# Turning the route rows two experts later in the dense half of a mixture-of-experts block

## What was changed

The number of the expert (counted from 0) in which the route rows of the first block's dense half are turned goes from 3 to 5. The copy to routeT, the bias sum and its addition to X follow in the expert behind it, so they go from 4 to 6. The instructions themselves stay as they are. In the seventh expert (number 6) the bias sum now stands behind the first group of slots, which uses bank 6 too.

```diff
-        ROUTE_AT = {(1, 0): 3, (1, 1): 1, (2, 0): 1, (2, 1): 4}
+        ROUTE_AT = {(1, 0): 5, (1, 1): 1, (2, 0): 1, (2, 1): 4}
```

## The computation

```python
h = x @ W_in + b_in
t = h.reshape(B * S, -1)
logits = t @ W_gate + b_gate
probs = jax.nn.softmax(logits, axis=-1)
topv, topi = jax.lax.top_k(probs, TOP_K)
topv = topv / jnp.sum(topv, axis=-1, keepdims=True)
route = jnp.zeros_like(probs).at[jnp.arange(t.shape[0])[:, None], topi].set(topv)
mid = jax.nn.relu(jnp.einsum('nd,edh->neh', t, W1) + b1)
eout = jnp.einsum('neh,ehd->ned', mid, W2) + b2
moe_out = jnp.einsum('ne,ned->nd', route, eout)
out = moe_out.reshape(B, S, -1) @ W_out + b_out
```

## Where the time went without the edit

| | before |
|---|---|
| median of 3 runs | 272.5 us (271.82 to 285.44) |
| the profiled execution's own time | 273.38 us |
| its span, slowest core | 271.6 us (cores 267.0 to 271.6) |
| TensorE busy (matmuls) | 241.2 us, 89% |
| VectorE busy | 218.7 us, 81% |
| ScalarE busy | 171.6 us, 63% |
| GpSimd busy | 106.7 us, 39% |
| mean granted clock of TensorE, slowest core | 0.956 |

### Its profile

How to read it: one execution, slowest core, us unless ns; L and a number is a source line. 1 busy time by engine, 2 the same in 40 slices (tenths; PEclk the granted TensorE clock), 3 DMA queues, 4 the chain that set the end, 5 groups by cost and what they waited for, 6 DMA issues and landing times.

```text
span 271.6 us, 7655 instructions; the slowest of 8 cores (267.0 to 271.6 us)
## 1 busy us (share of the span) xinstructions
PE 241.2 (89%) x2993; PEld 191.2 (70%) x2993; DVE 218.7 (81%) x623; ACT 171.6 (63%) x331; POOL 106.7 (39%) x132
## 2 busy tenths in 40 slices
PE   8799947999997989569697998599999999999995
PEld 4577717777797978447476665366777768989995
DVE  4949795489998786799979879957778947988975
ACT  1587972599935567313465383246676879979981
POOL 6013078459524543337372581566643300500000
PEclk9999995999999999957999999869999999999999
DMA  5678631160000101200000000000000000000000
GB/s 142 172 224 251 186 116 39 52 137 2 4 4 29 33 30 33 77 30 2 0 2 2 1 2 0 2 0 2 4 2 4 2 0 2 2 0 5 22 0 22
DMA packets 7045, 11.14 MB, mean 41 GB/s; under 512 B 826, under 2 KB 4794, under 8 KB 7010
## 3 DMA queue, kind: packets, MB, share of 16 engines
q1 hardware_dynamic: 6242, 9.08, 12.2%
q0 software_dynamic: 768, 1.58, 1.7%
HBM read 7.81 MB, written 2.84 MB: 39 GB/s over the span
## 4 chain that ended last, share of the span: by engine, by line
PE 66%; DVE 23%; ACT 3%; issue 3%; DMA 2%; SPq 1%; another core or an unknown queue 1%; DVEq 0%; ACTq 0%
PE PS L1764 7%; PE PS L660 5%; PE PS L662 5%; PE PS L663 5%; PE PS L622 4%; PE PS L624 4%; PE PS L623 4%; PE PS L1747 4%; DVE shared L1903 4%; PE PS L1744 4%; PE PS L1708 3%; PE PS L426 2%; DVE stage_km L1483 2%; DMA par<-p 2%; DVE mid_lo L885 2%
## 5 line engine op out<-in xcount | busy, mean ns | idle before, releaser
L1793 ACT ACTIVATE PT<-PS 128x512 f32<-128x512 f32 x80 | 45.1, 596 | 41.3 <-PE PS L1744 23.4
L770 ACT ACTIVATE shared<-PS,par 128x256 f32<-128x256 f32 (+1 forms) x96 | 50.4, 562 | 7.1 <-PE PS L624 4.2
L885 DVE TENSOR_TENSOR mid_lo<-shared,mid_hi 128x512 bf16<-128x512 f32 (+1 forms) x64 | 47.5, 756 | 7.7 <-ACT mid_hi L777 3.0
L660 PE MATMUL PS<-weights,mid_hi 128*128 128x128 bf16 x248 | 45.1, 225 | 0.2
L662 PE MATMUL PS<-weights,mid_hi 128*128 128x128 bf16 x248 | 45.2, 225 | 0.0
L663 PE MATMUL PS<-weights,mid_lo 128*128 128x128 bf16 x248 | 45.1, 225 | 0.0
L622 PE MATMUL PS<-t_hi,weights 128*128 128x256 bf16 (+1 forms) x92 | 28.1, 305 | 1.0 <-ACT shared L770 0.7
L624 PE MATMUL PS<-t_hi,weights 128*128 128x256 bf16 (+1 forms) x92 | 28.1, 305 | 0.0
L623 PE MATMUL PS<-t_lo,weights 128*128 128x256 bf16 (+1 forms) x92 | 28.1, 305 | 0.0
L1764 PE MATMUL PS<-PT,vaug 128*32 128x128 f32 x640 | 27.0, 289 | 0.0
L660 PEld LDWEIGHTS PS<-weights,mid_hi 128*128 128x128 bf16 x248 | 25.0, 101 | 1.7 <-issue 0.7
(11 more groups left out here) (292 smaller groups left out, 666.6 us busy)
## 6 DMA issues: line engine op xcount, KB each, us to landing
stage_km<-w SPq DMA_DIRECT2D x6, 512.0 KB, 5.2
stage_km<-w SPq DMA_DIRECT2D x4, 256.0 KB, 4.9
slots_d<-shared SPq DMA_DIRECT2D x1, 975.0 KB, 6.8
par<-p SPq DMA_DIRECT2D x1, 904.5 KB, 6.0
shared<-slots_d SPq DMA_DIRECT2D x3, 260.0 KB, 3.7
X<-x SPq DMA_DIRECT2D x2, 256.0 KB, 3.2
h<-pairs_d SPq DMA_DIRECT2D x2, 256.0 KB, 3.1
pairs_d<-shared POOLq DMA_INDIRECT x15
```

The source lines that it names most:

```text
L660: pe.matmul(o, m_h, w2_hi[:, e, ht, :], start=(ht == 0 and t == 0), stop=False, skip_group_check=True)
L770: act.activation(units_of(n, c, q, ht, ht + 1)[:, 0, :], bank[ht][:, 0:width], ACT.Relu, bias=b1[:, HT * e + ht:HT * e + ht + 1]).then_inc ...
L885: dve.tensor_tensor(lo, units, hi, ALU.subtract).then_inc(f["lo_dve"], 1)
L1793: act.activation(PT[:, i % RING, :, :], bank[4 + i % 2].rearrange("p (j q) -> p j q", j=4), ACT.Exp).then_inc(a["exp_done"], 1)
```

## Measured

New time over old: 1.0144, so slower.

The kernel became slower, by 0.8 to 2.1%: the time is 1.0144 times that of before, 95% interval 1.008 to 1.0208 (275.87 us against 271.82 us for the fastest of each). Some executions of either kernel had cores at a lower clock and took longer, so that the medians of all four, 277.4 us after and 278.97 us before, stand the other way round; the ratios and readings here leave such executions and cores out.

A forecast was written before the change was run, and what follows sets the result against it. In the first block's dense half, TensorE, ScalarE and VectorE hand each expert on to one another; 6.7 us saved less 0.6 and 1.5 leaves 4.6, giving 267.5 us, 8 in 10 between 264.5 and 271.5.

The forecast's parts named there:

- The 6.7 us of the early down product: Fourth expert: without the route rows ahead, the third down product ends near 41.0 in place of about 47.7, 6.7 us earlier.
- The bank 6 wait of 1.5 us: Seventh expert: the bias sum needs bank 6 behind the first group of slots; TensorE stands still some 1.5 us.
- counter-case near 273.5 us: Dense half: TensorE, fed in quarters, still loses its clock; bank 6 wait grows to 2.4 us, lowering it again; near 273.5.
- In the sixth expert the route rows wait again for VectorE's reading of a fold, about 0.6 us: Sixth expert of the first block's dense half: a returning cost of about 0.6 us ahead of the route rows.
- The shift should pass to the end: Behind the dense half: the 4.6 us gain reaches the kernel's end, since later stages only follow on.

## Review

### Why the prediction was wrong

**The time.** The forecast was 267.5 us, a gain of 4.6 us made of 6.7 saved, 0.6 and 1.5 paid back. The kernel came out 1.4% slower (275.87 us against 271.82 us, ratio 1.0144, interval 1.008 to 1.0208). The stage in question runs from VectorE's product for the chosen slots (about 35 us) to ScalarE's first rectification of the block stage; on cores 4 to 7, which set the time, it took 41.68 us before and 44.10 after.

**The main cause** is the new place of the bias sum behind the first group of slots, which holds bank 6: TensorE stands idle for 2.1 to 2.8 us on every core, and its clock then falls, so that the two groups of slots lie 10.12 us apart on core 7 in place of 5.71. With the bias sum in the free bank 7 and all else as in the changed kernel, the stage was 4.2 us shorter on cores 4 to 7 (40.32 us against 44.49 on the same chip), and the slowdown became a gain, ratio 0.9888 (0.9838 to 0.9938). With the bias sum alone moved, the route rows left where they were, the stage was 3.9 to 4.9 us longer on the four cores that can be compared.

**A second cost of about the same size** falls on cores 4 to 7 alone: TensorE's semaphore updates reached the other engines up to 4.6 us late while GpSimd's indirect scatters ran. Neither cost alone undoes the gain. With the first one gone the stage on these cores was 1.4 us shorter than before; with the second one gone from both kernels, 1.3 us shorter; with both there, it was 2.4 us longer.

**The 6.7 us of the early down product: right.** The forecast had the third down product end 6.7 us earlier once the route rows no longer stood ahead of it. The fold behind it began at 41.27 us on core 7 after the change and at 47.78 before, 6.5 us earlier, and ScalarE copied that fold at 42.42 in place of 49.91. On core 3 the copy of the seventh expert's fold came 13.4 us behind the slots product after, 19.3 before, 5.9 us earlier. The mean granted clock rose from 0.89 to 1.00 over 36.68 to 42.18 us and from 0.57 to 1.00 over 42.18 to 48.73.

**The bank 6 wait of 1.5 us: mis-sized.** The step "now TensorE would stand still for some 1.5 us of it" took part of the wait as covered by other products and put no price on the clock behind it. The wait measured 2.1 to 2.5 us on cores 4 to 7 and 2.8 on cores 0 to 3. Then, on core 7, the bias sum and the up products took 4.7 us (68.01 to about 72.7), for which the rows at full clock give 0.55 and 2.59 us, 1.6 us more. The bias sum itself, moved in here from the fifth expert, is the rest of the 4.4 us. In all the term is some 4.2 us and not 1.5. The prediction named a wait that grows to its full 2.4 us and a clock that falls behind it, but only in its counter-case near 273.5 us, outside its range, and there together with an early clock that stays low, which it did not.

**"In the sixth expert the route rows wait again for VectorE's reading of a fold, about 0.6 us": wrong on every core.** On cores 0 to 3 there was no such wait. On cores 4 to 7 it was 3.1 to 3.5 us, for a reason no step had: the held-back updates. On core 7 ScalarE got the fold at 53.22, where TensorE's records end it at 48.60. The kernel before had this too, by 0.4 to 1.8 us at the fold, and paid little for it; its wait of 5.50 us had kept TensorE behind. With the scatters replaced by plain transfers the hold-up was gone on all four cores.

**"The shift should pass to the end": not contradicted.** Core 7 needed 194.4 us from the block stage's first rectification to its end before, 193.0 after. There was only no gain left to pass on.

### What to carry to other kernels

When work is moved later on an engine, look up what its bank holds at the new place and when its reader in order lets go; a wait that up products filled before was paid in full here (2.1 to 2.8 us), as nothing of TensorE's own stood ahead of it, and the half clock behind it cost 1.6 us more on core 7. Ask also whether a free bank is at hand: moving the bias sum from bank 6 to bank 7 turned this loss into a gain. And a stall that is removed lets the engine run into whatever it was kept behind; compare all cores, by die, before a gain on one core is taken for the kernel's.

### What the runs showed of the hardware

TensorE's updates of semaphores can come several us after its records: on cores 4 to 7 alone, between about 47 and 55 us, those of one fold and four up products arrived within 0.2 us of each other, the fold's up to 4.6 us late, while the products ran on at full pace and VectorE's, ScalarE's and GpSimd's own updates came 0.01 us behind their records. In the changed kernel they arrived 0.75 to 1.28 us behind the end of GpSimd's last indirect scatter, and with the scatters taken out the hold-up was gone. In the profile such a wait reads "remote". The Trainium skill, "Perfetto Trace Analysis", section "Tensor Engine Instruction (MATMUL, LD_WEIGHTS)", says that a matmul's end is an estimate and that the update is pushed only once PSUM has acknowledged the write; that fits a record which ends before the release, and no run here shows which of the two, acknowledgement or delivery, was late. Nor do they show why only cores 4 to 7 have it, in all eight traces.

The clock fell after a wait of 2.09 us: the four stretches of core 7 shown above go from 1.00, with TensorE idle, to a mean of 0.66. The length of the wait alone does not decide it. On cores 5 and 6 of the changed kernel the clock stayed at 1.00 over the 5 us behind waits of 3.36 and 3.18 us, where it averaged 0.66 and 0.69 on cores 4 and 7 behind 3.06 and 3.50 us.
